# First attention of a two-block macaron kernel: head mean and variance scaling on ScalarE, reciprocal behind the root, a re-written first norm, idle transposes at the start

## The chip, the cores and the metric

The kernel runs on one core of a Trainium2 chip. The metric is device time of one execution in microseconds (us), lower is better; each kernel has several timed runs and one execution recorded by the hardware profiler. Engines are named as the profile names them: PE is TensorE (PEld its weight loads), DVE VectorE, ACT ScalarE, POOL GpSimd, SP SyncE, whose queue issues the DMAs. An execution here is limited by one long chain through all of them, so what counts is where an edit lies on that chain.

## The reference, cut to what matters

Six residual branches follow each other over 1024 tokens (2 x 512) of width 256. The second is the attention that the change touches:

```python
x = x + 0.5 * _L0_ffn_ref(_layernorm(x), ...)
x = x + _L0_attn_ref(_layernorm(x), ...)
x = x + 0.5 * _L0_ffn_ref(_layernorm(x), ...)
x = x + 0.5 * _L1_ffn_ref(_layernorm(x), ...)   # 32 experts, top 6
x = x + _L1_attn_ref(_layernorm(x), ...)
x = x + 0.5 * _L1_ffn_ref(_layernorm(x), ...)
```

```python
q, k, v = split(x @ w_qkv)                      # 16 heads of 16
q, k = apply_rope(q), apply_rope(k)
q, k = layernorm(q, scale, bias), layernorm(k, scale, bias)   # over each head's 16
a = tril((q k^T) ** 4)
out = ((a / a.sum(-1)) @ v) @ w_out
```

with `layernorm(x) = (x - mean) * rsqrt(var + 1e-5) * scale + bias`. For each token that is a mean and a variance for each of 32 heads (16 of q, 16 of k).

## The kernel before

The program is one hand-written stream of instructions for each engine, with semaphores between them; nothing reorders them. The tokens are eight tiles of 128 rows, four to a batch element b.

**The start.** SP loads X in four pieces, then the identity matrix and the weights. DVE takes the row statistics of batch 0 and batch 1 (`stats`, `moments`), ACT the roots (`deviation`), DVE writes the normalised rows XN (`norm`), PE transposes them in pairs of tiles (`ln_transposes`, `ln_pair`, L468), ACT copies them to XT (L1525). `keep_busy` (L476) is a row of transposes of the identity into a PSUM bank that nobody reads; before the change it stands in front of four later stages, but not at the start.

**The loop of the first attention's projections** (`attn0` of each engine). Round s starts tile s and carries four older tiles through their later steps:

- PE: projects tile s to q, k, v (L634), then transposes tile s-3 (L644).
- DVE: rope products of tile s (L1198, L1202); sum over each head of tile s-1 (L1212) and its scaling by 1/16 (L1213); sum of the squares of tile s-2 (L1219), its scaling plus eps (L1220), its reciprocal (L1221); the rest of tile s-3 after its rounding to bf16 (`rest`, L1266); the multiplication of tile s-2 by the reciprocal root (L1230).
- POOL: adds the rope products of tile s (L1886), subtracts the mean from tile s-1 (L1891), makes the low bf16 part of tile s-4 (`split_low`, L1877).
- ACT: copies v of tile s (L1626), scale and bias of tile s-3 out of PSUM (L1635) and its high bf16 part (L1615), squares tile s-1 (L1645), root for tile s-2 (L1651), mid bf16 part of tile s-4 (L1619).

A `ch.link` is an instruction of DVE that raises a semaphore on which DVE itself waits before the next one. The head statistics lie in small tiles of 128 x 32: hs1 (sum), hs2 (mean), hs3 (variance), hs4 (root), two buffers each. The profile calls all four "hs".

**What comes behind the loop.** The three bf16 parts of a batch's four tiles are stored to DRAM by SP (`store_part`, L325; the high part waits for sp_high, the mid part for sp_mid, the low part for sp_parts), and loaded again as stacks of scores operands (`load_stack`, L314), 64-row units. SP issues all stores of one half before the loads that need them, in a fixed order: half 0 of batch 0, loads of units 0 and 1, half 1 of batch 0, half 0 of batch 1, load of unit 2, and so on. The parts of batch 0 are complete with tile 3, whose mid part ACT makes in round 7. PE then computes the scores (L663) after a row of idle transposes that waits for the last tile, tile 7.

Of the kernel before, what the change touches and what calls it, by code (L numbers as in the profile page):

```python
# [58 lines left out]
def macaron_kernel(nc, d, out):  # L59
    ctx = ExitStack()  # L60
    with ctx:
# [68 lines left out]
        one = sb("one", [P, 1])  # L130

# [117 lines left out]
        a0_proj a0_v a0_rope a0_sum a0_mean a0_center a0_square a0_var a0_rstd a0_norm a0_full  # L249
# [208 lines left out]
        def _(pe):  # L458
# [550 lines left out]
            pe.wait_ge(S["ident_in"], 16)  # L1009
            ffn0()  # L1010
# [10 lines left out]
        def _(dve):  # L1021
# [83 lines left out]
            def ffn0():  # L1105
# [6 lines left out]
                for b in range(B):  # L1112
                    norm(0, b)
# [73 lines left out]
            def attn0():  # L1187
                dve.wait_ge(S["const_in"], 16 * 7)
                for s in range(T + 3):
# [16 lines left out]
                    if 0 <= t < T:  # L1206

                        r = t % 2
                        dve.wait_ge(S["a0_sum"], t + 1)
                        if t >= 2:  # L1210
                            dve.wait_ge(S["a0_center"], t - 1)
                        ch.link(v.tensor_reduce(hs1[:, r, :], Y4[t % 4].rearrange("p (h e) -> p h e", e=HD), AX_X, ALU.add))  # L1212
                        v.tensor_scalar(hs2[:, r, :], hs1[:, r, :], 1.0 / HD, None, ALU.mult).then_inc(S["a0_mean"], 1)  # L1213
                    t = s - 2
                    if 0 <= t < T:
# [3 lines left out]
                        ch.link(v.tensor_reduce(hs3[:, r, :], SQ[r].rearrange("p (h e) -> p h e", e=HD), AX_X, ALU.add))  # L1219
                        ch.link(v.tensor_scalar(hs3[:, r, :], hs3[:, r, :], 1.0 / HD, EPS, ALU.mult, ALU.add))  # L1220
                        v.reciprocal(hs3[:, r, :], hs3[:, r, :]).then_inc(S["a0_var"], 1)  # L1221
# [5 lines left out]
                    if 0 <= t < T:  # L1227
                        y = Y4[t % 4].rearrange("p (h e) -> p h e", e=HD)
                        dve.wait_ge(S["a0_rstd"], t + 1)
                        v.tensor_tensor(y, y, bc(hs4[:, t % 2, :], [P, 32, HD], 2), ALU.mult).then_inc(S["a0_norm"], 1)  # L1230
# [288 lines left out]
        def _(act):  # L1519
# [101 lines left out]
            def attn0():  # L1621
                act.wait_ge(S["attn0_in"], 48)
                for s in range(T + 4):
# [17 lines left out]
                    if 0 <= t < T:  # L1641
                        act.wait_ge(S["a0_center"], t + 1)
                        if t >= 2:
                            act.wait_ge(S["a0_var"], t - 1)
                        act_fn(SQ[t % 2], Y4[t % 4], ACT.Square).then_inc(S["a0_square"], 1)  # L1645
                    t = s - 2
                    if 0 <= t < T:
# [3 lines left out]
                        act_fn(hs4[:, t % 2, :], hs3[:, t % 2, :], ACT.Sqrt).then_inc(S["a0_rstd"], 1)  # L1651
                    t = s - 4
                    if 0 <= t < T:
                        split_mid(t, t % 2, PT[t // TB][1][:, :, (t % TB) * P:(t % TB + 1) * P], 4)

# [201 lines left out]
        def _(pool):  # L1857
# [14 lines left out]
            p.memset(one[:, :], 1.0)  # L1872
# [183 lines left out]
```

## Time and profile before

| | us |
|---|---|
| median of 3 timed runs | 939.0 (938.18 to 939.5) |
| profiled execution, whole | 936.96 |
| its span, first to last instruction | 935.1 |
| PE busy | 785.3 (84%) |
| DVE busy | 522.2 (56%) |
| ACT busy | 418.7 (45%) |
| POOL busy | 405.9 (43%) |

Busy shares are averages over stages with different limits. For this change the chain of waits and the order of instructions between 0 and 106 us tell more: the start takes 0 to 35 us, the loop of the projections 35 to 87 us, and the first attention's units follow.

### The profile page before, as it was taken

The page shows a single profiled execution, that of the slowest core. Times are in us where ns is not written, and L with a number is a line of the kernel's source. Part 1 is how long each engine was busy: PE and PEld are TensorE (multiplying, and loading weights), DVE is VectorE, ACT ScalarE, POOL GpSimd, SP SyncE. Part 2 cuts the span into 40 slices and gives each one's busy share as a digit, 9 for nine tenths or more (in the row PEclk, how much of TensorE's full clock was granted, in tenths as well). Part 3 has the DMA queues.
Part 4 walks back from the last instruction along what each step waited for, and adds up shares of the span by engine and source line. Part 5 has one row for each costly group of instructions (what it writes and reads, how often), then busy time and mean ns, then how long its engine had stood idle before and what let it go on. Part 6 is the DMA issues. An engine that isn't in the chain of part 4 may idle for free.

```text
span 935.1 us, 13972 instructions
## 1 busy us (share of the span) xinstructions
PE 785.3 (84%) x4132; PEld 463.0 (50%) x4132; DVE 522.2 (56%) x1372; ACT 418.7 (45%) x851; POOL 405.9 (43%) x494
## 2 busy tenths in 40 slices
PE   6874778768789999974889999988975979999990
PEld 4532224645567777752333323232323757777770
DVE  5895897653123333324578898877855123333341
ACT  3255786323113333345357777775773212333330
POOL 0254010057716667673212222221255726767673
PEclk9985899978989999996989999999998899999996
DMA  8926779813378777754635555211022359777766
GB/s 259 310 100 147 218 142 307 220 71 127 141 205 169 154 155 156 158 85 110 146 95 101 100 104 105 52 24 23 2 95 90 131 171 209 160 155 159 155 113 158
DMA packets 154259, 130.55 MB, mean 140 GB/s; under 512 B 50456, under 2 KB 150360, under 8 KB 153944
## 3 DMA queue, kind: packets, MB, share of 16 engines
q1 hardware_dynamic: 131160, 102.96, 41.4%
q0 software_dynamic: 23040, 26.83, 15.9%
q8 instruction: 33, 0.54, 0.2%
q14 instruction: 26, 0.21, 0.1%
HBM read 78.54 MB, written 55.16 MB: 143 GB/s over the span
## 4 chain that ended last, share of the span: by engine, by line
PE 52%; DVE 11%; issue 10%; DMA 10%; POOL 8%; ACT 6%; SPq 4%; POOLq 0%; ACTq 0%; DVEq 0%
PE PS L803 9%; PE PS L909 6%; PE PS L967 6%; PE PS L893 6%; POOL xbuf L1915 5%; PE PS L807 4%; PE PS L819 4%; DMA y1b<-stack_mem,meta_i 4%; PE PS L822 3%; PE PS L785 2%; PE PS L468 2%; PE PS L563 2%; DVE nm L1395 1%; POOL y1a L1931 1%; DMA parts<-W 1%
## 5 line engine op out<-in xcount | busy, mean ns | idle before, releaser
L1395 DVE TENSOR_REDUCE nm<-PS 128x1 f32<-128x512 f32 x256 | 162.3, 683 | 33.8 <-PE PS L893 33.4
L1815 ACT ACTIVATE e_mem<-PS 128x512 f32<-128x512 f32 x256 | 139.1, 599 | 55.9 <-PE PS L967 55.2
L1339 DVE COPY stack_mem<-PS 128x512 f32<-128x512 f32 x64 | 44.3, 692 | 188.7 <-PE PS L785 188.7
L803 PE MATMUL PS<-stack_mem,W 128*112 128x256 f32 x512 | 138.1, 392 | 3.1 <-DVE stack_mem L1339 3.1
L1915 POOL DMA_INDIRECT xbuf<-W,idx x96 | 95.0, 989 | 87.8 <-issue 80.1
L1716 ACT ACTIVATE stack_mem<-PS,meta_w 128x256 f32<-128x256 f32 x128 | 53.8, 471 | 137.4 <-PE PS L822 137.4
L893 PE MATMUL PS<-stack_mem 96*128 96x512 bf16 x256 | 96.9, 386 | 11.0 <-DVE nm L1395 4.3
L803 PEld LDWEIGHTS PS<-stack_mem,W 128*112 128x112 f32 x512 | 85.8, 177 | 38.4 <-issue 19.9
L967 PE MATMUL PS<-stack_mem 99*128 99x512 bf16 x256 | 96.8, 384 | 2.8 <-ACT e_mem L1815 2.1
L909 PE MATMUL PS<-e_mem,VA 128*32 128x512 f32 x512 | 69.1, 612 | 0.8 <-ACT e_mem L1815 0.7
L819 PE MATMUL PS<-stack_mem,e_mem 112*128 112x256 f32 x256 | 66.0, 380 | 2.2 <-ACT stack_mem L1716 2.2
L1725 ACT ACTIVATE e_mem<-PS 64x256 f32<-64x256 f32 x64 | 24.2, 378 | 96.2 <-PE PS L807 96.2
L807 PE MATMUL PS<-stack_mem,W 128*128 128x256 f32 x256 | 66.3, 382 | 0.0
L1976 POOL TENSOR_SCALAR WF<-XN 128x128 f32<-128x128 f32 x14 | 4.2, 300 | 134.8 <-DVE XN L1448 134.8
L967 PEld LDWEIGHTS PS<-stack_mem 99*128 99x128 bf16 x256 | 24.6, 97 | 75.5 <-ACT e_mem L1815 56.8
L1931 POOL DMA_INDIRECT y1a<-stack_mem,meta_i x32 | 49.7, 1553 | 14.4 <-issue 14.4
L1931 POOL DMA_INDIRECT y0a<-stack_mem,meta_i x32 | 49.8, 1556 | 13.9 <-issue 13.9
L1931 POOL DMA_INDIRECT y0b<-stack_mem,meta_i x32 | 49.7, 1554 | 13.0 <-issue 12.7
L1931 POOL DMA_INDIRECT y1b<-stack_mem,meta_i x32 | 49.6, 1551 | 12.0 <-issue 12.0
L807 PEld LDWEIGHTS PS<-stack_mem,W 128*128 128x128 f32 x256 | 49.2, 192 | 7.7
L893 PEld LDWEIGHTS PS<-stack_mem 96*128 96x128 bf16 x256 | 25.0, 98 | 50.5 <-DVE nm L1395 21.2
L819 PEld LDWEIGHTS PS<-stack_mem,e_mem 112*128 112x128 f32 x256 | 43.6, 190 | 6.6 <-issue 3.0
(213 smaller groups left out, 1326.1 us busy)
## 6 DMA issues: line engine op xcount, KB each, us to landing
stack_mem<-xbuf SPq DMA_DIRECT2D x64, 289.0 KB, 3.5
xbuf<-empty SPq DMA_DIRECT2D x2, 4624.0 KB, 26.8
parts<-W SPq DMA_DIRECT2D x64, 128.0 KB
stack_mem<-w_dram SPq DMA_DIRECT2D x128, 64.0 KB
stack_mem<-parts SPq DMA_DIRECT2D x32, 192.0 KB
stack_mem<-parts SPq DMA_DIRECT2D x64, 96.0 KB
stack_mem<-w_dram SPq DMA_DIRECT2D x64, 88.0 KB
W<-w_dram SPq DMA_DIRECT2D x1, 3080.0 KB, 17.2
```

The lines of the kernel that those rows point to most:

```text
L803: last = mm(PS[0:IA, 2 + 2 * (k % 2) + x, 0:CAP], weights(e, c, lo, IA), XBT[k % 2][:, c, :], start=(c == 0), stop=(c == C - 1))
L807: last = mm(PS[:, 2 + 2 * (k % 2), CAP:2 * CAP], weights(e, c, IA, P), XBT[k % 2][:, c, :], start=(c == 0), stop=(c == C - 1))
L819: mm(PS[:, 6 + s, 0:D], GEA[k % 2][0:IA, s * P:(s + 1) * P], W2E[k][0:IA, 0, :], start=True, stop=False)
L893: mm(PS[:, row_bank(z), :], QS[slot][0:96, x % MU, x // MU * P:(x // MU + 1) * P], KS[slot][0:96, x % MU, :], start=True, stop=True).then_ ...
L909: last = mm(PS[32 * m:32 * m + 32, 6, :], VA[:, u % 2, j, m // 2, :], E[j % 2][:, m, :], start=(j == 0), stop=(j == TB - 1), skip_group_ch ...
L967: mm(PS[:, y % 3, :], KS[u % 4][0:99, m, j * P:(j + 1) * P], QS[u % 4][0:99, m, :], start=True, stop=True).then_inc(S["u1_scores"], 1)
L1339: v.tensor_copy(XBT[k % 2], PS[:, k % 2, :].rearrange("p (c s) -> p c s", c=C)).then_inc(S["e_xbt"], 1)
L1395: v.tensor_reduce(nm[:, w % 2, x // MU, x % MU:x % MU + 1], PS[:, row_bank(z), :], AX_X, ALU.max, negate=True).then_inc(S["u1_maxed"], 1)
L1716: last = act_fn(OB[k][:, s, :], PS[:, 6 + s, 0:D], ACT.Copy, scale=meta_w[:, k, s:s + 1])
L1815: act_fn(E[j % 2][:, m, :], PS[:, y % 3, :], ACT.Exp, scale=SCALE1).then_inc(S["u1_exp"], 1)
L1915: p.indirect_dma_start(xbuf, bass.IndirectOffsetOnAxis(ap=idx[:, t, k:k + 1], axis=0), SRC[:, t, :], None, bounds_check=SLOTS - 1, oob_is_ ...
L1931: p.indirect_dma_start(y_dram[n][k % 2], bass.IndirectOffsetOnAxis(ap=meta_i[:, k, s:s + 1], axis=0), OB[k][:, s, :], None, bounds_check=B ...
```

## The change

It has four parts. In the loop, the scaling of the head sums by 1/16 (L1213) goes from DVE to ACT as a Copy with a scale, with a semaphore a0_total between them; the scaling of the variance and its eps (L1220) go into the root that ACT takes anyway (scale 1/16, bias from a new one-column tile epsv that POOL fills at the start); the reciprocal (L1221) is now taken behind the root, on hs4, straight in front of the multiplication. ACT's squaring step (L1645) moves to the end of its round, behind the mid part. In `ffn0`, the first norm of batch 0 is written inside the loop over batches. At the start of PE's program, 14 idle transposes stand behind the wait for the identity matrix.

```diff
@@ block.tensor
             pe.wait_ge(S["ident_in"], 16)
+            keep_busy(14, 7)
             ffn0()
@@ block.vector, ffn0
                     moments(0, b)
-                for b in range(B):
-                    norm(0, b)
+                    if b:
+                        norm(0, 0)
+                norm(0, 1)
@@ block.vector, attn0
                         if t >= 2:
-                            dve.wait_ge(S["a0_center"], t - 1)
-                        ch.link(v.tensor_reduce(hs1[:, r, :], Y4[t % 4]..., AX_X, ALU.add))
-                        v.tensor_scalar(hs2[:, r, :], hs1[:, r, :], 1.0 / HD, None, ALU.mult).then_inc(S["a0_mean"], 1)
+                            dve.wait_ge(S["a0_mean"], t - 1)
+                        v.tensor_reduce(hs1[:, r, :], Y4[t % 4]..., AX_X, ALU.add)\
+                            .then_inc(S["a0_total"], 1)
...
                         dve.wait_ge(S["a0_square"], t + 1)
-                        ch.link(v.tensor_reduce(hs3[:, r, :], SQ[r]..., AX_X, ALU.add))
-                        ch.link(v.tensor_scalar(hs3[:, r, :], hs3[:, r, :], 1.0 / HD, EPS, ALU.mult, ALU.add))
-                        v.reciprocal(hs3[:, r, :], hs3[:, r, :]).then_inc(S["a0_var"], 1)
+                        if t >= 2:
+                            dve.wait_ge(S["a0_rstd"], t - 1)
+                        v.tensor_reduce(hs3[:, r, :], SQ[r]..., AX_X, ALU.add)\
+                            .then_inc(S["a0_var"], 1)
...
                         dve.wait_ge(S["a0_rstd"], t + 1)
+                        ch.link(v.reciprocal(hs4[:, t % 2, :], hs4[:, t % 2, :]))
                         v.tensor_tensor(y, y, bc(hs4[:, t % 2, :], [P, 32, HD], 2), ALU.mult).then_inc(S["a0_norm"], 1)
@@ block.scalar, attn0
+                act.wait_ge(S["pool_const"], 4)
...
                     t = s - 1
                     if 0 <= t < T:
-                        act.wait_ge(S["a0_center"], t + 1)
+                        act.wait_ge(S["a0_total"], t + 1)
                         if t >= 2:
-                            act.wait_ge(S["a0_var"], t - 1)
-                        act_fn(SQ[t % 2], Y4[t % 4], ACT.Square).then_inc(S["a0_square"], 1)
+                            act.wait_ge(S["a0_center"], t - 1)
+                        act_fn(hs2[:, t % 2, :], hs1[:, t % 2, :], ACT.Copy, scale=1.0 / HD).then_inc(S["a0_mean"], 1)
...
-                        act_fn(hs4[:, t % 2, :], hs3[:, t % 2, :], ACT.Sqrt).then_inc(S["a0_rstd"], 1)
+                        act_fn(hs4[:, t % 2, :], hs3[:, t % 2, :], ACT.Sqrt, bias=epsv[:, 0:1], scale=1.0 / HD)\
+                            .then_inc(S["a0_rstd"], 1)
                     t = s - 4
                     if 0 <= t < T:
                         split_mid(t, t % 2, ...)
+                    t = s - 1
+                    if 0 <= t < T:
+                        act.wait_ge(S["a0_center"], t + 1)
+                        if t >= 2:
+                            act.wait_ge(S["a0_var"], t - 1)
+                        act_fn(SQ[t % 2], Y4[t % 4], ACT.Square).then_inc(S["a0_square"], 1)
@@ block.gpsimd
             p.memset(one[:, :], 1.0)
+            p.memset(epsv[:, :], EPS)
```

The order of DVE's instructions in one round in the middle of the loop, before: line, operation, output and input tiles (W is the area of the bf16 parts and their rests, e_mem and stack_mem hold the rope products and the tiles), and the semaphores that it waits for.

```order
L1198 TENSOR_TENSOR e_mem<-PS,rope_c 128x512 [waits a0_sum,a0_proj]
L1202 TENSOR_TENSOR e_mem<-PS,rope_s 128x32x8 x2
L1212 TENSOR_REDUCE hs<-stack_mem 128x32 [waits a0_center,a0_sum]
L1213 TENSOR_SCALAR hs<-hs 128x32 [waits dve_self]
L1219 TENSOR_REDUCE hs<-stack_mem 128x32 [waits a0_square]
L1220 TENSOR_SCALAR hs<-hs 128x32 [waits dve_self]
L1221 RECIPROCAL hs<-hs 128x32 [waits dve_self]
L1266 TENSOR_TENSOR W<-e_mem,W 128x512 [waits sp_high]
L1230 TENSOR_TENSOR stack_mem<-stack_mem,hs 128x512 [waits a0_rstd]
```

And the same round now:

```order
L1201 TENSOR_TENSOR e_mem<-PS,rope_c 128x512 [waits a0_sum,a0_proj]
L1205 TENSOR_TENSOR e_mem<-PS,rope_s 128x32x8 x2
L1215 TENSOR_REDUCE hs<-stack_mem 128x32 [waits a0_mean,a0_sum]
L1224 TENSOR_REDUCE hs<-stack_mem 128x32 [waits a0_rstd,a0_square]
L1271 TENSOR_TENSOR W<-e_mem,W 128x512 [waits sp_high]
L1234 RECIPROCAL hs<-hs 128x32 [waits a0_rstd]
L1235 TENSOR_TENSOR stack_mem<-stack_mem,hs 128x512 [waits dve_self]
```

Two of ten instructions are gone, three waits of DVE on itself have become one, and the wait for ACT's root now stands in front of the reciprocal.

ACT's round before, from the copy of v on:

```order
L1626 ACTIVATE V<-PS 128x256 [waits a0_proj]
L1635 ACTIVATE e_mem<-PS,lnsb 128x512 [waits sp_rest,sp_psum]
L1615 ACTIVATE W<-e_mem 128x4x128 [waits a0_full]
L1645 ACTIVATE stack_mem<-stack_mem 128x512 [waits a0_var,a0_center]
L1651 ACTIVATE hs<-hs 128x32 [waits a0_norm,a0_var]
L1619 ACTIVATE W<-W 128x4x128 [waits sp_rest]
```

And now:

```order
L1632 ACTIVATE V<-PS 128x256 [waits a0_proj]
L1641 ACTIVATE e_mem<-PS,lnsb 128x512 [waits sp_rest,sp_psum]
L1620 ACTIVATE W<-e_mem 128x4x128 [waits a0_full]
L1652 ACTIVATE hs<-hs 128x32 [waits a0_center,a0_total]
L1658 ACTIVATE hs<-hs,epsv 128x32 [waits a0_norm,a0_var]
L1624 ACTIVATE W<-W 128x4x128 [waits sp_rest]
L1668 ACTIVATE stack_mem<-stack_mem 128x512 [waits a0_var,a0_center]
```

The mean (L1652) stands in the place of the square, the square behind the mid part.

DVE's instructions at the start, batch 1's statistics and both norms, before:

```order
L1028 BN_STATS st<-X 128x6 x4
L1040 BN_AGGR mv<-st 128x2 x4
L1042 TENSOR_SCALAR rv<-mv 128x4
L1043 RECIPROCAL rv<-rv 128x4
L1048 TENSOR_SCALAR XN<-X,mv,rstd 128x256 x8
```

And now:

```order
L1030 BN_STATS st<-X 128x6 x4
L1042 BN_AGGR mv<-st 128x2 x4
L1044 TENSOR_SCALAR rv<-mv 128x4
L1045 RECIPROCAL rv<-rv 128x4
L1050 TENSOR_SCALAR XN<-X,mv,rstd 128x256 x8
```

Nothing has moved here: the new loop writes the same row of instructions.

## Rows read from the trace of the kernel before

**Rows 1.** Chain that ended last, 64 to 110 us: start, us, engine and line.
```profile
67.70 0.68 DVE e_mem L1198
...
72.35 0.53 ACT W L1619
```

**Rows 2.** Timeline of DVE, one round (tile 4): start, us, engine, line, operation.
```profile
51.67 0.68 DVE L1198 TENSOR_TENSOR e_mem<-PS,rope_c 128x512 f32<-128x512 f32 x1
...
52.93 0.67 DVE L1212 TENSOR_REDUCE hs<-stack_mem 128x32 f32<-128x512 f32 x1
53.64 0.76 DVE L1213 TENSOR_SCALAR hs<-hs 128x32 f32<-128x32 f32 x1
54.31 0.67 DVE L1219 TENSOR_REDUCE hs<-stack_mem 128x32 f32<-128x512 f32 x1
55.02 0.55 DVE L1220 TENSOR_SCALAR hs<-hs 128x32 f32<-128x32 f32 x1
55.60 0.35 DVE L1221 RECIPROCAL hs<-hs 128x32 f32<-128x32 f32 x1
55.87 0.63 DVE L1266 TENSOR_TENSOR W<-e_mem,W 128x512 f32<-128x512 f32 x1
56.42 0.68 DVE L1230 TENSOR_TENSOR stack_mem<-stack_mem,hs 128x512 f32<-128x512 f32 x1
57.01 0.69 DVE L1198 TENSOR_TENSOR e_mem<-PS,rope_c 128x512 f32<-128x512 f32 x1
```

**Rows 3.** Timeline of ACT in the same round.
```profile
53.31 0.63 ACT L1615 ACTIVATE W<-e_mem 128x512 bf16<-128x512 f32 x1
...
56.10 0.21 ACT L1651 ACTIVATE hs<-hs 128x32 f32<-128x32 f32 x1
```

**Rows 4.** Timeline of POOL in the same round.
```profile
53.09 1.27 POOL L1886 TENSOR_TENSOR stack_mem<-e_mem 128x512 f32<-128x512 f32 x1 [2.90 <-DVE e_mem L1202]
54.48 1.06 POOL L1891 TENSOR_TENSOR stack_mem<-stack_mem,hs 128x512 f32<-128x512 f32 x1
56.91 1.21 POOL L1877 TENSOR_TENSOR W<-W 128x512 bf16<-128x512 f32 x1 [1.38 <-ACT W L1619]
```

**Rows 5.** Timeline of PE, 51.6 to 61.7 us: transposes and projections of a round.
```profile
51.80 0.66 PE L644 MATMUL PS<-ident,stack_mem 128*128 128x128 f32 x4 [0.41 <-DVE stack_mem L1230]
52.30 2.75 PE L634 MATMUL PS<-WA,XT 128*128 128x512 f32 x8
...
57.64 4.44 PE L634 MATMUL PS<-WA,XT 128*128 128x512 f32 x8
```

**Rows 6.** Timeline of DVE, start of round 2.
```profile
41.03 0.68 DVE L1198 TENSOR_TENSOR e_mem<-PS,rope_c 128x512 f32<-128x512 f32 x1
```

**Rows 7.** Timeline of SP and of PE, the start.
```profile
2.77 0.47 SPq L277 DMA_DIRECT2D ident<-ident_dram  x1
...
8.76 2.79 PE L468 MATMUL PS<-ident,XN 128*128 128x128 f32 x12 [8.76 <-DVE XN L1048]
```

**Rows 8.** DMA issues, 0 to 40 us: KB, us from issue to landing.
```profile
ident<-ident_dram SPq DMA_DIRECT2D x1, 64.0 KB, 3.7
```

**Rows 9.** Timeline of PE: idle transposes elsewhere, and the first scores.
```profile
83.15 3.25 PE L476 MATMUL PS<-ident 128*128 128x128 f32 x14 [0.87 <-ACT e_mem L1635]
87.80 3.46 PE L663 MATMUL PS<-stack_mem 128*128 128x512 bf16 x9 [1.40 <-DMA stack_mem<-parts]
...
177.72 1.69 PE L476 MATMUL PS<-ident 128*128 128x128 f32 x14
...
431.72 3.68 PE L476 MATMUL PS<-ident 128*128 128x128 f32 x16 [14.74 <-DVE X L1034]
```

**Rows 10.** Stretches of 1 us: busy PE, PEld, DVE, ACT, POOL; PEclk, DMA, GB/s.
```profile
58.00:59.00 1.00, 1.00 (x2) 0.34 (x1) 0.96 (x4) 0.97 (x2) 0.68 (x2) 0.50 0.00 0
...
435.00:436.00 1.00, 0.67 (x4) 0.28 (x3) 1.00 (x4) 0.00 (x0) 0.00 (x0) 0.50 0.00 0
...
437.00:438.00 1.00, 0.24 (x3) 0.00 (x1) 1.00 (x3) 0.93 (x2) 0.00 (x0) 1.00 0.00 0
```

More of the change, by code:

```diff
@@ L130, in macaron_kernel @@
         one = sb("one", [P, 1])
+        epsv = sb("epsv", [P, 1])
         turn = sb("turn", [P, 1])
@@ L248, in macaron_kernel @@
         ff_pad ff_log ff_lcopy ff_lt ff_shift ff_exp ff_a ff_acopy ff_g ff_gt ff_z ff_out ff_done
-        a0_proj a0_v a0_rope a0_sum a0_mean a0_center a0_square a0_var a0_rstd a0_norm a0_full
+        a0_proj a0_v a0_rope a0_sum a0_total a0_mean a0_center a0_square a0_var a0_rstd a0_norm a0_full
         sp_psum sp_high sp_rest sp_mid sp_parts sp_stored00 sp_stored01 sp_stored10 sp_stored11
@@ L1210, in attn0 @@
                         if t >= 2:
-                            dve.wait_ge(S["a0_center"], t - 1)
-                        ch.link(v.tensor_reduce(hs1[:, r, :], Y4[t % 4].rearrange("p (h e) -> p h e", e=HD), AX_X, ALU.add))
-                        v.tensor_scalar(hs2[:, r, :], hs1[:, r, :], 1.0 / HD, None, ALU.mult).then_inc(S["a0_mean"], 1)
+                            dve.wait_ge(S["a0_mean"], t - 1)
+                        v.tensor_reduce(hs1[:, r, :], Y4[t % 4].rearrange("p (h e) -> p h e", e=HD), AX_X, ALU.add)\
+                            .then_inc(S["a0_total"], 1)
                     t = s - 2
@@ L1218, in attn0 @@
                         dve.wait_ge(S["a0_square"], t + 1)
-                        ch.link(v.tensor_reduce(hs3[:, r, :], SQ[r].rearrange("p (h e) -> p h e", e=HD), AX_X, ALU.add))
-                        ch.link(v.tensor_scalar(hs3[:, r, :], hs3[:, r, :], 1.0 / HD, EPS, ALU.mult, ALU.add))
-                        v.reciprocal(hs3[:, r, :], hs3[:, r, :]).then_inc(S["a0_var"], 1)
+                        if t >= 2:
+                            dve.wait_ge(S["a0_rstd"], t - 1)
+                        v.tensor_reduce(hs3[:, r, :], SQ[r].rearrange("p (h e) -> p h e", e=HD), AX_X, ALU.add)\
+                            .then_inc(S["a0_var"], 1)
                     t = s - 3
```

## The prediction, made before the changed kernel was run

> **What bounds the kernel now.** I read the chain of waits first, then the timelines of one round of the projection loop, engine by engine, then PE's clock in stretches. Between 35 and 75 us the chain is almost all DVE: one rope, reduce, scaling and multiplication after the other, with ACT and POOL in between only for short handovers. It leaves the loop at ACT's mid part of tile 3, at 72.35 us [rows 1]; from there on it is SP's stores of batch 0's parts, their landing, the loads of the first units and the scores. So the end of the whole execution moves with the moment at which tile 3's mid part is done, not with the end of the loop.
>
> One round in the middle of the loop shows DVE full [rows 2]: it starts at 51.67, the next starts at 57.01, that is 5.34 us, and each instruction starts as the one before ends. From start to start the steps are: rope 1.26 (51.67 to 52.93), head sum 0.71, its scaling 0.67, square sum 0.71, its scaling 0.58, reciprocal 0.27, rest 0.55, multiplication 0.59. The reader should see two things: the two scalings of only 32 columns cost nearly as much as a pass over 512, and an instruction behind a self-wait starts 0.04 after the end of its predecessor (0.67 becomes 0.71), while one without it starts 0.09 before (0.76 becomes 0.67). Round 2 starts at 41.03 [rows 6], round 7 at 67.70 [rows 1]: five rounds in 26.67, the same 5.33 each.
>
> The other engines have room. POOL works 1.27 + 1.06 + 1.21 = 3.54 a round [rows 4]. PE needs 0.50 + 2.75 = 3.25 from the start of a tile's transposes to the end of the next projection at full clock [rows 5].
>
> **The change, part by part.** *DVE's round.* Removed: the scaling of the sum (0.67) and of the variance (0.58), 1.25. The sums lose their self-wait: a reduction of 0.67 that lets the next one start 0.09 before its end costs 0.58 for 0.71, twice, 0.26. The reciprocal moves: where it stood it cost 0.27, now it has a self-wait behind it and costs 0.35 + 0.04 = 0.39, that is 0.12 more. A new round is 1.26 + 0.58 + 0.58 + 0.55 + 0.39 + 0.59 = 3.95. If the reductions keep 0.71 it is 4.21; that is the other bound. I take 3.98, near the first, because the unlinked step in the row is as small an operation as these outputs.
>
> *Who waits for ACT now.* In the new order the high part of the third tile back ends 53.31 + 0.63 = 53.94, that is 2.27 after the round's start [rows 3]. Behind it come the mean and the root. The root of 32 columns took 0.21 [rows 3]; a Copy of the same size is bounded below by nothing and above by the 0.63 of a 512-column pass, and I take the 0.21. The square sum ends 1.84 + 0.67 = 2.51 after the start; the root then runs from 2.6 to 2.8, and the reciprocal's turn on DVE is at 2.97. It fits by about 0.15, so the wait that is now in front of the reciprocal costs nothing as long as PE's transposes are not slow. With 0.63 for the Copy the root ends at 3.3 and the round becomes 4.3.
>
> *The mean's path.* POOL adds the rope products until 54.36 (2.69 after the start) in any case and subtracts the mean from 54.48 [rows 4]; the mean now is there at about 2.5, so POOL loses nothing. The square behind it ends about 4.4 after the start, and DVE asks for it 1.84 into the next round, 5.8. Its move to the end of ACT's round is free for the same reason, and what was queued behind it gains: in round 7 the mid part of tile 3 began 72.35 - 67.70 = 4.65 after the round's start [rows 1], behind the square and the root. Now only the root is in front of it: it starts at about 2.8. That is 1.8 earlier.
>
> *ScalarE for a multiplication.* The scaling row above is 0.76 on a full DVE; the root of the same size is 0.21 on an ACT that is idle there. The Trainium skill speaks against the move: ScalarE: Activation LUTs, section Rules for kernel authors, sends additions and multiplications to VectorE, as faster per element. By that rule the scaling would stay, and 5 x 0.67 = 3.4 us less would come back.
>
> *The sum for the loop.* Five rounds (2 to 6) at 5.33 - 3.98 = 1.35 each give 6.7, the mid part 1.8, together 8.5. If a round is 4.21 it is 5 x 1.12 + 1.8 = 7.4.
>
> *The norm by batch.* It is the same row of instructions in the same order (front part), so it costs and gives nothing.
>
> *The idle transposes.* The identity is issued at 2.77 and lands 3.7 later, at 6.47 [rows 7, 8]. Before, PE started on XN at 8.76, and 12 transposes took 2.79, 0.23 each: the price of half clock, as 14 in 3.25 elsewhere, where full clock takes 14 in 1.69 [rows 7, 9]. (PEclk reads 1.00 there from the start on, which the durations contradict.) So 14 idle ones keep PE from 6.47 to about 9.72, and XN waits up to 1.0 us. What comes back is a clock that rises earlier: the first 16 transposes cost 16/14 x 3.25 = 3.7 at half and 1.9 at full clock. So between 1.0 lost and 1.8 - 1.0 = 0.8 gained. I take 0.2 lost, since part of the 16 is still done at half clock and ACT's copies follow in any case.
>
> *Nothing else is late.* Tile 7's idle transposes end at 86.40 and the scores start at 87.80 on their DMA [rows 9], so the last tile has 1.4 to spare. It gains six rounds, 8.1, against 8.5: 1.0 is left. POOL's one-column memset lies ahead of work that waits for other things.
>
> **How it adds up.** 8.5 less 0.2 is 8.3. The profiled execution took 936.96 with a span of 935.1; it would be 928.7. The median before is 2.0 above it, so the forecast for the median is 939.0 - 8.3 = 930.7.
>
> **The rivals.** *Half clock every second tile.* Already before, the projection of a tile took 2.75 or 4.44 [rows 5], the latter at a granted clock of 0.50 [rows 10], in two of the four rounds 3 to 6. It was hidden under 5.34. With 3.98 it is not: 0.63 + 4.44 = 5.07 is 1.1 late, two times 2.2: 932.9. For it: PE still idles before its transposes. Against it: PE's idle time in a round at full clock shrinks from 5.34 - 3.25 = 2.1 to 3.98 - 3.25 = 0.7. Chance 0.16.
>
> *The last tile becomes late.* Its three last rounds have no rope to hide ACT's new mean and root behind the high part. If they grow by 2.5 in all, the scores start 1.5 late: 932.2. Chance 0.08.
>
> *The idle transposes do not raise the clock.* Then they only push XN back by 1.0: 939.0 - 8.5 + 1.0 = 931.5. In the trace the clock goes from 0.50 to 1.00 between 436 and 437 us, where since 431.72 PE had done nothing but transposes [rows 9, 10]. The Trainium skill states the opposite, in TensorE: Matmul & The Clock Gate, section Part 4: PE-mode transpose: there a transpose does not count as busy time for the clock. The trace decides, so 0.06.
>
> *Slower.* PE stays at half clock through all of rounds 2 to 6. Then a round is PE's, 2 x 3.25 = 6.5 instead of 5.34. Rounds 3 to 6 lose 4 x 1.16 = 4.6, the start 1.0; round 2 (1.35) and the mid part (1.8 less 0.5 for slow transposes) are gained: 939.0 + 5.6 - 2.7 = 941.9. It decides from the point where transposes and projection together exceed 5.34. Against it: PE without a pause rose to full clock everywhere in the rows. Chance 0.04.
>
> *No change:* the shorter rounds are eaten up by handovers that no row shows; with a gain of 8.3, they would have to take (8.3 - 1.9)/5 = 1.3 a round. Within 0.2% of 939.0: 0.05.
>
> **How the numbers follow.** The forecast has 0.61, the first rivals 0.16, 0.08 and 0.06, all faster: 0.91. Within 0.2% (1.9 us, about what a measurement of this kernel can tell from no change) 0.05, slower 0.04. For the range, the low end is the full 8.5 with 0.8 gained at the start and the runs' own scatter of 0.8: 928.9. The high end takes in the rival of the clock with half of the start's loss and the same scatter: 934.2.
>
> **What would show it.** Round 2 to round 7 in about 19.9 us instead of 26.67, DVE without a gap before the reciprocal, and the mid part of tile 3 about 3 us into round 7. The first rival shows as projections of 4.4 with DVE idle before its rope, the second as a score that waits for the idle transposes and not for its DMA, the third as a first XN transpose at 9.7 still at 0.23 each behind it. The forecast is wrong if ACT's mean or root takes over 0.5, if the root regularly ends after the rest, or if the stores do not move with the mid part.

## The result, and the profile after

The changed kernel takes 934.97 us (median of 7 runs, 931.74 to 936.59) against 939.0 (938.18 to 939.9) for the kernel before: ratio 0.9952, 95% interval 0.9936 to 0.9967. It is faster, by 4.0 us. The forecast was a gain of 8.3 us and a range of 928.9 to 934.2; the time lies 0.8 above that range. The profiled execution took 934.74, its span is 932.9, 2.2 below before's 935.1.

One round of DVE in the middle of the loop answers to [rows 2] (columns as there):

```profile
50.13 0.68 DVE L1201 TENSOR_TENSOR e_mem<-PS,rope_c 128x512 f32<-128x512 f32 x1
50.73 0.74 DVE L1205 TENSOR_TENSOR e_mem<-PS,rope_s 128x256 f32<-128x256 f32 x2
51.39 0.67 DVE L1215 TENSOR_REDUCE hs<-stack_mem 128x32 f32<-128x512 f32 x1
51.98 0.67 DVE L1224 TENSOR_REDUCE hs<-stack_mem 128x32 f32<-128x512 f32 x1
52.58 0.79 DVE L1271 TENSOR_TENSOR W<-e_mem,W 128x512 f32<-128x512 f32 x1
53.29 0.34 DVE L1234 RECIPROCAL hs<-hs 128x32 f32<-128x32 f32 x1
53.66 1.17 DVE L1235 TENSOR_TENSOR stack_mem<-stack_mem,hs 128x512 f32<-128x512 f32 x1
54.75 0.68 DVE L1201 TENSOR_TENSOR e_mem<-PS,rope_c 128x512 f32<-128x512 f32 x1
```

The scalings are gone and DVE stands nowhere, yet the round is 4.62, not 3.98. The multiplication takes 1.17 where it took 0.68, the rest 0.79 where it took 0.63. POOL in the same round, for [rows 4]:

```profile
51.55 1.27 POOL L1901 TENSOR_TENSOR stack_mem<-e_mem 128x512 f32<-128x512 f32 x1 [1.89 <-DVE e_mem L1205]
52.78 1.50 POOL L1906 TENSOR_TENSOR stack_mem<-stack_mem,hs 128x512 f32<-128x512 f32 x1
54.24 1.61 POOL L1892 TENSOR_TENSOR W<-W 128x512 bf16<-128x512 f32 x1
```

The subtraction grew from 1.06 to 1.50 and the low part from 1.21 to 1.61, with unchanged sizes. ACT's new mean and root, for [rows 3], and the mid part of tile 3 in round 7:

```profile
52.30 0.21 ACT L1652 ACTIVATE hs<-hs 128x32 f32<-128x32 f32 x1
52.68 0.32 ACT L1658 ACTIVATE hs<-hs,epsv 128x32 f32<-128x32 f32 x1 [0.17 <-DVE hs L1224]
...
66.79 0.61 ACT L1624 ACTIVATE W<-W 128x512 bf16<-128x512 f32 x1
```

The root ends at 53.00, before DVE's reciprocal at 53.29. PE at the start, at the end of the loop and at the fourth unit, for [rows 7, 9]:

```profile
6.85 3.25 PE L477 MATMUL PS<-ident 128*128 128x128 f32 x14 [6.85 <-DMA ident<-ident_dram]
9.89 2.52 PE L469 MATMUL PS<-ident,XN 128*128 128x128 f32 x12
12.59 0.65 PE L496 MATMUL PS<-XT,WF 128*32 128x128 f32 x16 [0.17 <-ACT XT L1530]
...
80.73 3.18 PE L477 MATMUL PS<-ident 128*128 128x128 f32 x14 [0.87 <-ACT e_mem L1641]
83.75 1.35 PE L664 MATMUL PS<-stack_mem 128*128 128x512 bf16 x6
...
110.97 1.85 PE L664 MATMUL PS<-stack_mem 128*128 128x512 bf16 x4 [3.45 <-DMA stack_mem<-parts]
```

And DVE at the start of rounds 2 and 7, for [rows 6] and [rows 1]:

```profile
41.31 0.69 DVE L1201 TENSOR_TENSOR e_mem<-PS,rope_c 128x512 f32<-128x512 f32 x1 [0.63 <-PE PS L635]
...
64.01 0.68 DVE L1201 TENSOR_TENSOR e_mem<-PS,rope_c 128x512 f32<-128x512 f32 x1
```

In these traces round 2 is 0.28 later than before (41.03 to 41.31), round 7 is 3.69 earlier (67.70 to 64.01), the mid part of tile 3 5.46 earlier (72.25 to 66.79 as ACT's timeline has it), the first scores only 4.05 earlier (87.80 to 83.75): they now follow directly on the idle transposes, without a wait for their DMA.

### The profile page after: what moved, and what is told of

Same layout as the page of the kernel before. It is cut to its first block, busy times and chain, and to the rows that moved or that the text cites. A ratio compares the mean times of both kernels' runs of the same rounds, so it can differ in the third digit from the quotient of the medians.

```text
span 932.9 us, 14004 instructions
## 1 busy us (share of the span) xinstructions
PE 779.1 (84%) x4146; PEld 462.3 (50%) x4146; DVE 517.6 (55%) x1356; ACT 421.2 (45%) x859; POOL 409.6 (44%) x495
## 4 chain that ended last, share of the span: by engine, by line
PE 61%; DVE 10%; issue 8%; POOL 7%; DMA 6%; ACT 6%; SPq 2%; POOLq 0%; ACTq 0%; DVEq 0%
PE PS L804 13%; PE PS L910 6%; PE PS L808 6%; POOL xbuf L1930 6%; PE PS L820 6%; PE PS L968 6%; PE PS L894 6%; PE PS L823 4%; PE PS L786 3%; PE PS L564 2%; PE PS L469 2%; DVE nm L1400 1%; DMA stack_mem<-parts 1%; ACT e_mem L1829 1%; DMA parts<-W 1%
```

## The experiments

The runs come in four groups: E1 to E4, E5 to E8, E9 to E12, E13 and E14. Each group has its own runs of the kernel before (medians 939.03, 938.14, 939.42 and 938.95), and the ratios go by these. All edits are against the changed kernel, except those of E5 and E13, which are against the kernel before. The theories have letters of their own in each group, as the quoted expectations name them.

**E1: the reciprocal root in PSUM.** The multiplication then has one operand from SBUF.

```diff
-        hs4 = sb("hs4", [P, 2, 32])
+        hs4 = PS[:, 2:4, 0:32]
```

> The changed kernel with one edit: the root and reciprocal tile hs4 lies in PSUM instead of SBUF, so DVE's multiplication reads one SBUF and one PSUM operand instead of two SBUF operands. Theory A (the multiplication and POOL's subtraction and low part slow each other down because all of them read two operands from SBUF at the same time): the multiplication falls from 1.17 us to about 0.7, POOL's subtraction from 1.50 to about 1.1 to 1.2, a round from 4.63 to about 4.1, and the mid part of tile 3 starts about 2 us earlier than 66.8. Theory B (the multiplication is slow by itself, from the self-wait in front of it or from ACT's traffic): it stays near 1.17 and the round near 4.6. The whole time falls by less than the loop does, if what comes behind the loop has become the bound: 0 to 2 us below the changed kernel.

933.89 us, ratio 0.9941 (0.9918 to 0.9964). DVE's timeline of one round:

```profile
55.73 0.80 DVE L1271 TENSOR_TENSOR W<-e_mem,W 128x512 f32<-128x512 f32 x1
56.45 0.35 DVE L1234 RECIPROCAL PS<-PS 128x32 f32<-128x32 f32 x1
56.83 0.69 DVE L1235 TENSOR_TENSOR stack_mem<-stack_mem,PS 128x512 f32<-128x512 f32 x1
57.44 0.68 DVE L1201 TENSOR_TENSOR e_mem<-PS,rope_c 128x512 f32<-128x512 f32 x1
```

The multiplication is back at 0.69, the round (53.28 to 57.44) is 4.16, round 7 starts at 61.60 and the first scores at 79.54, 8.26 ahead of before: nearly the forecast's 8.3. POOL's subtraction keeps its 1.50 (60.10 to 61.60), where the expectation had 1.1 to 1.2: the rest in front of it still reads two operands from SBUF. The median gained only 5.1, and E1's interval overlaps the changed kernel's. So there are two questions: what the two engines do to each other, and where the rest of the gain goes behind the loop.

**E2: the fourth unit's loads ahead of the last store of parts** on SP's queue, since its scores waited 3.45 for them (row at 110.97).

```diff
             load_unit0(2)
+            load_unit0(3)
             store_half(0, 1, 1)
-            for u in range(3, 8):
+            for u in range(4, 8):
```

> The changed kernel with one edit on SP: the load of unit 3 is issued ahead of the eight stores of the last half of batch 1, not behind them. Theory C (the gain of the loop is lost where unit 3 waits for its operands, whose load is queued behind these stores): unit 3's scores start at about 106 to 107 us instead of 110.97 and the whole is 2 to 4 us below the changed kernel. Theory D (the DMA rate or a later unit limits, whatever the order): the scores of unit 3 or of unit 6 wait as long, and the time stays within 0.5 us.

934.56 us, ratio 0.9932 (0.9906 to 0.9958). The fourth unit no longer waits; the fifth waits 1.72 instead. Against the changed kernel the intervals overlap, so the times tell no gain. These waits also differ from execution to execution: with the same instructions up to there as the changed kernel, E6 waits 1.16 for the third unit's load and 0.39 for the fourth's.

**E3: without the idle transposes at the front.**

```diff
             pe.wait_ge(S["ident_in"], 16)
-            keep_busy(14, 7)
```

> The changed kernel without the 14 idle transposes at the start. If they delay XN's first transposes more than their clock gives back, PE starts on XN at about 8.8 instead of 9.9, round 0 starts 0.3 to 0.4 us earlier (35.0 instead of 35.31), and the whole time is 0 to 0.5 us lower, hardly to be told from none. If they help, round 0 starts later than 35.3 and the time is higher.

932.42 us, ratio 0.9923 (0.99 to 0.9947). Round 2 starts at 40.74, 0.57 before the changed kernel's. That is less than the scatter: round 2 starts between 39.94 and 41.58 in the eight traces with these transposes, and between 40.33 and 41.32 in the eight without. The medians are 2.6 apart, but the intervals overlap. So no cost of these transposes is shown, neither in the trace nor in the time.

**E4: E1, E2 and E3 together, and the rest moved behind the multiplication** on DVE.

```diff
-                    t = s - 3
-                    if 0 <= t < T:
-                        rest(t, t % 2, FULL[t % 2]..., 4)
                     t = s - 2
                     ...
                         v.tensor_tensor(y, y, bc(hs4[:, t % 2, :], [P, 32, HD], 2), ALU.mult).then_inc(S["a0_norm"], 1)
+                    t = s - 3
+                    if 0 <= t < T:
+                        rest(t, t % 2, FULL[t % 2]..., 4)
```

> The changed kernel with hs4 in PSUM, unit 3's load ahead of the last stores, no idle transposes, and DVE's rest behind the multiplication instead of in front of the reciprocal. If theories A and C hold, the gains add up as far as they lie on one chain: rounds of about 4.1, the last tile done about 3 us earlier, unit 3 without a wait of its own, 928 to 931 us in all. If the time behind the loop is limited by something else, it stays at 933 to 935.

933.52 us, ratio 0.995 (0.9928 to 0.9971). The rounds missed (about 4.1 was expected): they take 5.29. The rest, now beside POOL's low part (52.73 to 53.89), takes 1.48 (52.96 to 54.44), and DVE stands 0.36 for the root that the rest had covered. The order of two instructions costs 1.13 a round against E1 (4.16), more than the change gained in a round (5.34 to 4.62). The kernel's time is E1's all the same, in the expectation's second range: the last tile's rounds became shorter by the same edit (see "Nothing else is late" below).

**E5 to E8: where the gain goes behind the loop.** In its trace E1 is 8.5 ahead of before where the first attention's last product ends (149.47 for 158.01), 4.05 where the second attention's projections start (434.02 for 438.07), and 2.8 in the span. In between, PE stands at half clock after two gaps in which it has nothing to do (columns: stretch, length, PE busy, PEclk, DMA, GB/s):

```profile
175.00:182.00 7.00, 5.56 (x43) 0.50 0.01 2
250.00:264.00 14.00, 9.98 (x32) 0.51 0.61 174
```

The additions put idle transposes into the gaps, in the kernel before (E5, the control), the changed one (E6) and the one with E1's and E3's edits (E8); E7 is the last without the additions.

```diff
-                keep_busy(14, 1)
+                keep_busy(30, 1)
...
+                keep_busy(44 - 16 * n, 3)
                 for r in range(2):
                     pe.wait_ge(S[f"g_scatter{r}"], (n + 1) * 4 * TOPK * 16)
...
+                keep_busy(90, 4)
                 pe.wait_ge(S["y_sum"], 1)
```

> The kernel before, with more idle transposes in three later gaps of TensorE: 30 in place of 14 ahead of the transposes of the shared expert's norm (gap from 179.4 to 181.8), 44 (28 in the second layer) ahead of the wait for the scatter (gap from 251.5 to 258.1), 90 ahead of the wait for the second attention's input (gap of 14.7 before 431.7). They all fit into idle time at 0.12 us each. It is the control of the two below. Theory A (the projections' gain is real where attention ends, and goes later as TensorE stands at half clock for longer after these gaps): the stretches at 0.50 from 184.9 to 187.2, 256 to 266 and 432 to 437 shrink; the kernel gains 3 to 7 us: 932 to 936. Theory B (the gain goes into waits for transfers or other engines; the clock's stretches only go along with it): no gain, 938 to 940.

> The changed kernel with the same additional idle transposes in the three later gaps. A: with the clock held in both, the difference to the kernel before with the same additions is what the projections are worth at the end of attention, 2.0 to 3.0 us less; 929 to 933. B: the same time as the changed kernel, 934 to 936, since the gaps end when their transfers land.

> The changed kernel with the reciprocal root in PSUM (no second operand from SBUF in the multiplication) and without the idle transposes at the front. Both theories: rounds of 4.15, round 2 at 40.5 to 40.8, attention ends 8.5 to 9 us sooner than before. A: the end is earlier by less than that, by an amount that the stretches at half clock decide: 929 to 933. B: 5 to 6 us earlier, 933 to 934, as the waits behind take 3 us or more.

> The one above with the additional idle transposes in the three later gaps. A: nearly all that is ahead at the end of attention (8 to 9 us) is still there at the end of the kernel, against the kernel before with the same additions: 924 to 928. B: no faster than without these additions, 930 to 934.

| | us | ratio (95%) |
|---|---|---|
| E5 before + additions | 937.59 | 1.0 (0.9979 to 1.0021) |
| E6 changed + additions | 931.4 | 0.9933 (0.9913 to 0.9953) |
| E7 root in PSUM, no idle transposes at the front | 931.62 | 0.9927 (0.9907 to 0.9947) |
| E8 the same + additions | 928.46 | 0.9894 (0.9871 to 0.9916) |

The control missed: the additions alone give nothing to the kernel before, although its granted clock rose (from 0.83 to 1.00 between 179 and 189 us, from 0.70 to 0.88 between 250 and 264). E8 is 9.1 below E5, about what it is ahead at its first scores (79.35 for 88.08), and its 928.46 lies below theory B's 930 to 934 and 0.5 above A's 924 to 928; E6 and E7 lie in A's ranges. The clock of E8 in the stretches around E1's:

```profile
169.00:176.00 7.00, 5.54 (x56) 1.00 0.45 189
176.00:183.00 7.00, 5.24 (x29) 0.76 0.01 2
244.00:258.00 14.00, 10.88 (x72) 0.88 0.49 152
```

But E7, without the additions, is back at full clock at 256 us:

```profile
175.00:180.00 5.00, 3.58 (x33) 0.50 0.00 0
256.00:260.00 4.00, 3.22 (x17) 1.00 0.72 200
```

And the profiled execution of E7, its fastest with 928.44, is 8.2 ahead of before's at its first scores (79.58 for 87.80) and still 8.5 ahead in the span (926.6 for 935.1), even 1.4 shorter than E8's (928.0). Its median is 6.5 below before, and the intervals of E7 and E8 overlap. So it is shown that a gain at the scores can reach the end nearly whole (E8 against E5). That the additions hold it, as theory A says, is not shown: A missed the control, and E7's execution did without them. For the changed kernel itself the median with the additions (E6) is 3.6 lower than without, from different groups and with intervals that overlap; that they help it is not shown either.

**E9: POOL's two long instructions cut**, DVE's untouched (the mean is subtracted from 2 of 32 heads and the low part formed for 1 of 4 blocks, the others being set to zero at the start, so part of the result is left out).

```diff
-                        p.tensor_tensor(y, y, bc(hs2[:, t % 2, :], [P, 32, HD], 2), ALU.subtract)
+                        p.tensor_tensor(y[:, 0:2, :], y[:, 0:2, :], bc(hs2[:, t % 2, 0:2], [P, 2, HD], 2), ALU.subtract)
...
-                        split_low(t, t % 2, PT[t // TB][1][:, :, cols], PT[t // TB][2][:, :, cols], 4)
+                        p.tensor_tensor(PT[t // TB][2][:, 0:1, cols], R1[t % 2]...[:, 0:1, :], PT[t // TB][1][:, 0:1, cols], ALU.subtract)
```

> The changed kernel with GpSimd's two long operations of a round cut: the mean is subtracted on 2 of 32 heads, the low part is formed on 1 of 4 blocks (part of the computation is left out). VectorE's instructions are untouched. Theory A (VectorE's operations with two SBUF operands are slowed by GpSimd's running beside them): the multiplication falls from 1.17 to 0.68, the first remainder from 0.79 to 0.67, the round from 4.63 to 4.0 to 4.1; tile 7 starts at 61.0 to 61.6; the kernel ends 5 to 9 us ahead of before: 929 to 933. Rival C (the round is set by a circle of waits between the engines, and the operations only stretch into it): the multiplication keeps 1.17, and the round stays over 4.5.

The loop alone can be read here, since other values go through the later stages (935.53 us, ratio 0.9957, 0.9939 to 0.9974). The multiplication falls to 0.91 and the round to 4.38: in the right direction, but not to 4.0 to 4.1. The multiplication runs from 52.82 to 53.73, and POOL's small low part from 52.77 to 53.19: it ends 0.54 after it. That suggests that the two engines don't share, but take turns.

**E10: variance scaling and reciprocal back on DVE as before. E11: mean scaling back on DVE.** Each takes back one half of what the change moved off DVE.

```diff
-                        v.tensor_reduce(hs3[:, r, :], SQ[r]..., AX_X, ALU.add).then_inc(S["a0_var"], 1)
+                        ch.link(v.tensor_reduce(hs3[:, r, :], SQ[r]..., AX_X, ALU.add))
+                        ch.link(v.tensor_scalar(hs3[:, r, :], hs3[:, r, :], 1.0 / HD, EPS, ALU.mult, ALU.add))
+                        v.reciprocal(hs3[:, r, :], hs3[:, r, :]).then_inc(S["a0_var"], 1)
...
-                        ch.link(v.reciprocal(hs4[:, t % 2, :], hs4[:, t % 2, :]))
...
-                        act_fn(hs4[:, t % 2, :], hs3[:, t % 2, :], ACT.Sqrt, bias=epsv[:, 0:1], scale=1.0 / HD)\
+                        act_fn(hs4[:, t % 2, :], hs3[:, t % 2, :], ACT.Sqrt)\
```

```diff
-                        v.tensor_reduce(hs1[:, r, :], Y4[t % 4]..., AX_X, ALU.add).then_inc(S["a0_total"], 1)
+                        ch.link(v.tensor_reduce(hs1[:, r, :], Y4[t % 4]..., AX_X, ALU.add))
+                        v.tensor_scalar(hs2[:, r, :], hs1[:, r, :], 1.0 / HD, None, ALU.mult).then_inc(S["a0_mean"], 1)
...
-                        act_fn(hs2[:, t % 2, :], hs1[:, t % 2, :], ACT.Copy, scale=1.0 / HD).then_inc(S["a0_mean"], 1)
```

> The changed kernel with the variance's scaling and epsilon back on VectorE and its reciprocal ahead of the root, as before; the mean's scaling stays on ScalarE. Sum of rows: 0.58 for the scaling and some 0.1 for the rest come back. Theory A: 4.65 to 4.8 a round if the multiplication then falls beside a gap of GpSimd and takes 0.68, 5.2 to 5.3 if it stays at 1.17 beside GpSimd's work. Rival (each edit is worth its own instructions, nothing interacts): 5.3. The kernel: 936 to 938.

> The changed kernel with the mean's scaling back on VectorE; the variance's scaling stays in ScalarE's root. Sum of rows: 0.67 for the scaling and 0.1 for the reduction come back. Theory A: 4.7 to 4.8 a round if the multiplication and the first remainder then stand beside less of GpSimd's work, 5.3 to 5.4 if they don't. Rival (nothing interacts): 5.4. The kernel: 936 to 938.

E10: 941.02 us, ratio 1.0018 (0.9999 to 1.0037), a round of 5.74. E11: 943.57 us, ratio 1.004 (1.002 to 1.006), a round of 5.90. All expectations missed: the rounds are longer even than by the sums of rows (5.3 and 5.4), and longer than before's 5.34, although DVE has one instruction fewer than there. DVE and POOL in E10:

```profile
52.12 0.18 DVE L1225 TENSOR_SCALAR hs<-hs 128x32 f32<-128x32 f32 x1
52.33 0.35 DVE L1226 RECIPROCAL hs<-hs 128x32 f32<-128x32 f32 x1
52.60 1.21 DVE L1271 TENSOR_TENSOR W<-e_mem,W 128x512 f32<-128x512 f32 x1
53.73 1.64 DVE L1235 TENSOR_TENSOR stack_mem<-stack_mem,hs 128x512 f32<-128x512 f32 x1
```

```profile
52.21 1.05 POOL L1906 TENSOR_TENSOR stack_mem<-stack_mem,hs 128x512 f32<-128x512 f32 x1
53.55 1.28 POOL L1892 TENSOR_TENSOR W<-W 128x512 bf16<-128x512 f32 x1 [0.28 <-ACT W L1624]
```

The variance scaling, 0.55 in [rows 2], takes 0.18 here. The rest ends 0.55 after POOL's subtraction (53.26), the multiplication 0.54 after POOL's low part (54.83).

**E13 and E14: turns, or a price of its own?** E13 is the kernel before with the two sums in PSUM, so that a scaling reads no SBUF; E14 the changed kernel with the rows that the rest reads in PSUM, the multiplication unchanged.

```diff
-        hs1 = sb("hs1", [P, 2, 32])
+        hs1, hv = PS[:, 2:4, 0:32], PS[:, 2:4, 64:96]
...
-                        ch.link(v.tensor_reduce(hs3[:, r, :], SQ[r]..., AX_X, ALU.add))
-                        ch.link(v.tensor_scalar(hs3[:, r, :], hs3[:, r, :], 1.0 / HD, EPS, ALU.mult, ALU.add))
+                        ch.link(v.tensor_reduce(hv[:, r, :], SQ[r]..., AX_X, ALU.add))
+                        ch.link(v.tensor_scalar(hs3[:, r, :], hv[:, r, :], 1.0 / HD, EPS, ALU.mult, ALU.add))
```

```diff
-        FULL = [e_mem[:, 3072 + 512 * r:3584 + 512 * r] for r in range(2)]
+        FULL = [PS[:, 2 + r, :] for r in range(2)]
```

> The kernel before with the two head sums (the scalings' operands) in PSUM; DVE's first sum also waits for ACT's copy of V, which is long done then. Theory L (turns: a VectorE scaling from SBUF to SBUF, or an operation with two SBUF operands, waits until the GpSimd instruction under way ends, and GpSimd's next waits for it): the scalings of 0.76 and 0.55 were mostly such waits and take 0.2 to 0.25 each here, while the remainder then waits for the subtraction and takes 0.85 to 0.95 in place of 0.63; the round is 4.8 to 4.95 in place of 5.34. Rival P (the scaling's price is its own, as the prediction's sum took it): 0.76 and 0.55 stay, the round stays at 5.3.

> The changed kernel with the full-precision rows (FULL) in PSUM, so that the remainder has one SBUF operand, while the multiplication keeps two; TensorE also waits for the last remainder ahead of the first scores. Theory L, by turns: the remainder takes 0.68 without a wait, the subtraction 1.06 in place of 1.50, the multiplication waits only for the subtraction's end and takes 0.8 to 0.85 in place of 1.17, the low part waits for it and takes about 1.6; the round is 4.15 to 4.2 in place of 4.63. Rival (the multiplication is slowed in proportion to what runs beside it): it keeps 1.1 to 1.2 and the round 4.5 or more.

E13, timeline of DVE:

```profile
53.77 0.19 DVE L1214 TENSOR_SCALAR hs<-PS 128x32 f32<-128x32 f32 x1
...
54.59 0.19 DVE L1221 TENSOR_SCALAR hs<-PS 128x32 f32<-128x32 f32 x1
...
55.09 0.96 DVE L1267 TENSOR_TENSOR W<-e_mem,W 128x512 f32<-128x512 f32 x1
56.31 0.69 DVE L1231 TENSOR_TENSOR stack_mem<-stack_mem,hs 128x512 f32<-128x512 f32 x1 [0.27 <-ACT hs L1652]
```

Both scalings take 0.19, and 0.3 of what that saves comes back at once in the rest, as it now meets the subtraction (0.96 for 0.63). The round is 5.13, not the expected 4.8 to 4.95: the wait of 0.27 for ACT's root in the last row was not foreseen. The kernel: 939.46 us, ratio 0.9999 (0.9974 to 1.0025); a round 0.2 shorter does not show in the time.

E14, timelines of DVE and of POOL:

```profile
51.46 0.67 DVE L1273 TENSOR_TENSOR W<-PS,W 128x512 f32<-128x512 f32 x1
...
52.43 0.83 DVE L1237 TENSOR_TENSOR stack_mem<-stack_mem,hs 128x512 f32<-128x512 f32 x1
53.19 0.68 DVE L1203 TENSOR_TENSOR e_mem<-PS,rope_c 128x512 f32<-128x512 f32 x1
```

```profile
51.66 1.06 POOL L1908 TENSOR_TENSOR stack_mem<-stack_mem,hs 128x512 f32<-128x512 f32 x1
52.67 1.61 POOL L1894 TENSOR_TENSOR W<-W 128x512 bf16<-128x512 f32 x1
```

Every number is as the turns gave it: the subtraction 1.06, the multiplication 0.83, the low part 1.61, the round 4.18 (49.01 to 53.19). The kernel: 935.27 us, ratio 0.9963 (0.9938 to 0.9989). So E13 shows that most of the scalings' prices was waiting, and E14 that the engines take turns and do not slow each other in proportion.

**E12: the fastest version.** E8's edits and E2's order of loads.

> The fastest so far (root in PSUM, no idle transposes at the front, more of them in the three later gaps) with the loads of the fourth unit ahead of the last store of parts on SP's queue. If the wait of 2 us of that unit's scores for its load is on the path to the end: 926 to 927.5. If what it gains is lost to the store and the units behind: 928 to 930.

927.77 us, ratio 0.9872 (0.9839 to 0.9905): 11.7 below the runs of before in its group, the lowest median of all runs here, and just between the expectation's two ranges. The fourth unit doesn't wait for its load (in E8 0.62); the third waits 0.86 (in E8 2.10: the 2 us of the expectation were the third unit's). Against E8 the intervals overlap, so what the order of loads adds is not settled. E12 and E8 beat both kernels.

## Why the prediction was wrong

**The step that failed: the removed scalings at 0.67 and 0.58, and with it the round of 3.98.** The sum took them as the scalings' own work. A scaling of 32 columns is at most 0.18 to 0.19 of work (E10, E13); the rest of its time was a wait for POOL. In the kernel before, the scaling of the sum (53.64 to 54.40) ends 0.04 after POOL's add (54.36), the scaling of the variance (55.02 to 55.57) 0.03 after POOL's subtraction (55.54) [rows 2, 4]. Both stood until POOL was through. Without them DVE reaches the rest and the multiplication while POOL is at work, and stands there. The same arithmetic holds wherever the instructions meet: in all 130 cases in the loops of the sixteen traces in which a rest or multiplication with two operands from SBUF starts while POOL is at work, it ends 0.54 to 0.56 behind POOL's instruction. Some of them:

```
kernel    DVE instruction   its start   POOL's instruction ends   its end   behind POOL
after     rest              52.58       52.82                     53.37     0.55
after     multiplication    53.66       54.28                     54.83     0.55
E4        rest              52.96       53.89                     54.44     0.55
E9        multiplication    52.82       53.19                     53.73     0.54
E10       multiplication    53.73       54.83                     55.37     0.54
E11       rest              54.73       55.36                     55.90     0.54
E11       multiplication    56.20       56.91                     57.46     0.55
E13       rest              55.09       55.50                     56.05     0.55
E14       multiplication    52.43       52.72                     53.26     0.54
```

POOL waits likewise: in after its subtraction ends 0.91 after the rest (53.37 to 54.28), its low part 1.02 after the multiplication (54.83 to 55.85). The round is a chain of turns: add 1.27, rest 0.55, subtraction 0.91, multiplication 0.55, and 1.34 from there through the next rope products to the next add at 56.17, together 4.62. In the kernel before, rest and multiplication ran from 55.87 to 57.10, nearly all in a pause of POOL (55.54 to 56.91): there the scalings waited for POOL, and these two did not. The Trainium skill states such a rule in SBUF — State Buffer, section Who interferes with whom: a VectorE instruction with two inputs from SBUF, or a tensor_scalar in a two-port mode, contends with GpSimd, and whoever issues first holds the shared ports for the whole instruction. By that rule an operand in PSUM ends the wait, and the traces agree: 1.17 became 0.69 in E1, the scalings 0.19 in E13.

**The loop's sum.** Five rounds and the mid part were put at 8.5 (6.7 and 1.8). With rounds of 4.54 on average (41.31 to 64.01) for the forecast 3.98, the rounds gave 3.97 and the mid part is 5.46 earlier. Its own term, 2.8 after the start of round 7, was right (66.79 - 64.01 = 2.78).

**"Nothing else is late" failed too.** The last tile's idle transposes were to end 8.1 earlier; they start 2.42 earlier (83.15 to 80.73). The last rounds have no rope products, and there DVE's rest waits for ACT's high part (1.49 and 1.84 in the changed kernel), which waits for PE's transposes, which wait for DVE's multiplication. Work taken off DVE elsewhere shortens nothing in such a circle. The last two transposes in the kernel before, the changed one and E1:

```profile
77.19 1.11 PE L644 MATMUL PS<-ident,stack_mem 128*128 128x128 f32 x4 [2.89 <-DVE stack_mem L1230]
81.16 1.12 PE L644 MATMUL PS<-ident,stack_mem 128*128 128x128 f32 x4 [2.86 <-DVE stack_mem L1230]
...
73.59 1.11 PE L645 MATMUL PS<-ident,stack_mem 128*128 128x128 f32 x4 [3.72 <-DVE stack_mem L1235]
78.75 1.11 PE L645 MATMUL PS<-ident,stack_mem 128*128 128x128 f32 x4 [4.04 <-DVE stack_mem L1235]
...
70.25 1.11 PE L645 MATMUL PS<-ident,stack_mem 128*128 128x128 f32 x4 [3.25 <-DVE stack_mem L1235]
74.62 1.11 PE L645 MATMUL PS<-ident,stack_mem 128*128 128x128 f32 x4 [3.25 <-DVE stack_mem L1235]
```

Once around takes 3.97 before, 5.16 now and 4.37 in E1. The 0.4 between before and E1 is the reciprocal, which the change put between the rest and the multiplication (0.39 from start to start); the 0.79 from E1 to the changed kernel is the multiplication, 1.49 there (77.21 to 78.70) for 0.69. In E4, with the rest behind the multiplication, the circle takes 3.95 again (73.03 to 76.98). The scores now wait for the idle transposes and not for the DMA, in the changed kernel as in E1, which is the sign that the second rival named. It put the scores 1.5 late; 5.46 ahead they would have started at 82.34, and they started at 83.75, 1.41 late. Its cause was not ACT's mean and root, which end before the reciprocal's turn in these rounds too (71.68 for 71.99). So the sum of the measured terms is: 5.46 for the mid part less 1.41 for the last tile, 4.05 at the first scores, and 4.03 in the median. That it agrees so well is luck: the profiled execution itself ends only 2.2 ahead. Behind the scores it waits 3.45 for the fourth unit's load, where before waited 1.02 for the third's, and its clock stretches differ (PE at 0.51 from 179 to 189, before at 0.83).

**That a gain at the scores arrives whole at the end** was taken for granted. E1 was 8.26 ahead at its scores and 5.1 in the median; E8 held 9.1 against its control, and E7's profiled execution 8.5. What decides how much arrives stays open.

**What was right.** The reductions without self-wait (0.59, forecast 0.58), the reciprocal's 0.37 (0.39), the mean's 0.21, the root ready before the reciprocal's turn, the square's free move. The root with its bias from a tile costs 0.32 and not 0.21, and ACT's idle time hides it. The first rival, projections at half clock every second tile, did not come: they all take 2.75 in rounds 3 to 6. The 0.2 lost at the start can neither be confirmed nor refuted: the 0.28 at round 2 is less than the scatter of that start between traces (E3). The clock did rise earlier: 16 matrix products at 12.59 take 0.65, with nothing but transposes ahead of them, where before they took 1.08 at 11.48 (0.64 to 0.67 in the eight traces with the idle transposes, 0.77 to 1.08 in the eight without); XN starts later for it (9.89 for 8.76). The Trainium skill, TensorE: Matmul & The Clock Gate, section Part 4: PE-mode transpose, says that transposes don't count for the clock; this trace disagrees, as the one of before did. The norm by batch was not run by itself; among the traces without idle transposes, round 2 starts at 40.33 to 41.29 with it and at 41.03 to 41.32 without, so no loss shows. As to moving a multiplication of 32 columns to ScalarE, which the prediction weighed as a rule against the change: its work is about the same on both engines (0.19 on DVE in E13, 0.21 on ACT), and with it back on DVE (E11) the turns with POOL make the round 5.90.

## What to carry to other kernels

Before an instruction's duration on DVE is taken as what its removal gives, hold its end against the ends of POOL's instructions: if it ends a few hundredths (or one instruction's length) behind them each time, the duration is a wait, and the wait moves to the next instruction that reads two operands from SBUF. Then lay out both engines' turns on one line, order included, and look for an operand that can lie in PSUM. Look also at the rounds in which a loop runs out: there the chain can be a circle through other engines, and an instruction put into it counts in full. And follow a gain to the end of the program, in more than one execution: by the spans of E1, of the changed kernel and of E7, between a third and all of it arrived.

## What the runs showed of the hardware beyond what was expected

DVE and POOL take turns in these loops: a DVE instruction of 512 columns with two SBUF operands that starts while POOL is at work ends 0.54 to 0.56 behind POOL's instruction, a scaling of 32 columns 0.03 to 0.06, however long they had waited. A reduction, a reciprocal or a rope product (one operand in PSUM) beside POOL takes its usual time (0.67, 0.34 and 0.68 in the rows of the changed kernel). Because of it, with one half of the scalings' move taken back the kernel is 1.6 and 4.2 us slower than before (E10, E11; E10's interval just touches no change), and with both halves in place it is 4.0 us faster.
